# A small vision transformer tower: tokens in four tiles of four images x 32 tokens plus one tile of all late tokens

### What does this kernel compute?

```python
h = _L0_tok_ref(x, ...)             # 5 shifted copies, 16x16 patches: layer norm over 3840 numbers, then 3840 -> 192
h = concatenate([cls_tok, h], 1)    # 16 images x 37 tokens x 192
h = h + attn(layernorm(h), ...)     # q, k, v; rotary; causal softmax per head; 192 -> 192
h = h + ffn(layernorm(h), ...)      # top-2 of 8 experts of rank 16 added to q, k, v; full softmax per head; 192 -> 192
```

### What does the change do?

- A main tile holds 4 images x 32 slots (tokens 1 to 31 of each image and the class token). One more tile holds the last 5 tokens of all 16 images, 80 rows. Each layer has 5 token units in place of 8, and the loop has 14 steps in place of 18.
- Attention of a main tile multiplies values by block-diagonal probabilities of 4 images (128 x 128), which ScalarE writes from the transposed probabilities. In the causal layer a main tile needs only its own 32 keys; in the second layer it also needs the 5 late keys, and so the late unit's values, spread by a selection matmul.
- Late queries have an attention unit of their own: queries of all heads set block-wise, scores against all 37 keys, and a masked sum over heads after the product. In the first layer its result feeds the late token unit of the second layer, which has a step of its own without other attention work; in the second layer it comes last.
- Embedding: outer windows are scaled by gamma on ScalarE as they are cut to the high part; VectorE forms the low part from the loaded weights. The channel sums move from GpSimd to VectorE. First halves of the windows are issued ahead of second halves, and 16 windows of the second half are held back in place of 14. Tiles 2 to 4 wait for the whole second half.
- The matmuls that only kept TensorE running near the end, the softmax cut in three for the last unit, and 4 of the 13 warm-up matmuls are gone.

The core of the diff:

```diff
+MAIN = 4
+TILES = MAIN + 1
+SLOT = 32
+PER = IMG // MAIN
+NMAIN = SLOT - 1
+LEFT = SEQ - SLOT
+NLEFT = IMG * LEFT
...
+        vs = sb("vs", [P, MAIN, HEADS, 32])
...
+        pbd = spare[:, 0:16 * P].rearrange("p (g s i q) -> p g s i q", g=4, s=4, i=PER)
...
+        TOKENS = [(0, 0), (0, 1), (0, 2), (0, 3), (0, 4), (1, 0), (1, 1), (1, 4), (1, 2), (1, 3)]
+        ATTEND = [(0, 0), (0, 1), (0, 2), (0, 3), (0, 4), (1, 0), (1, 1), (1, 2), (1, 3), (1, 4)]
+        STEP = [1, 2, 3, 4, 5, 8, 9, 10, 11, 12]
+        STEPS = STEP[-1] + 2
...
-            nc.gpsimd.tensor_tensor(xsum[:], xin[:, 0], xin[:, 1], ALU.add).then_inc(channel_sums, 1)
-            pool.wait_ge(pixels_squared, 2)
-            nc.gpsimd.tensor_tensor(xsq[:, 1], xsq[:, 0], xsq[:, 1], ALU.add).then_inc(channel_sums, 1)
-            for h in range(2):
-                pool.wait_ge(d_x[2][h], 16)
+            nc.gpsimd.tensor_copy(mk[:, P:2 * P + SEQ], cn[:, C_MASK:C_LEFT]).then_inc(pool_filled, 1)
             pool.wait_ge(channel_sums, 1)
-            nc.gpsimd.tensor_tensor(xsum[:], xsum[:], xin[:, 2], ALU.add).then_inc(channel_sums, 1)
-            pool.wait_ge(pixels_squared, 3)
-            pool.wait_ge(channel_sums, 2)
-            nc.gpsimd.tensor_tensor(xsq[:, 1], xsq[:, 1], xsq[:, 0], ALU.add).then_inc(channel_sums, 1)
...
+            def outer_w_high(c):
+                if c == 0:
+                    act.wait_ge(d_gb, 16)
+                act.wait_ge(d_w[c][0], 16)
+                for k in range(4):
+                    nc.scalar.activation(ws[:, c, k, 0:DIM], win[:, c, k], ACT.Copy,
+                                         scale=gb[:, 10 * c + k, 0:1]).then_inc(outer_high, 1)
...
+            def pt_evac(m):
+                n = 3 if m < MAIN else 4
+                act.wait_ge(probs_cleared, 1)
+                act.wait_ge(probs_t, m + 1)
+                if m >= 1:
+                    act.wait_ge(attended, m)
+                src = bank[2].rearrange("p (g s q) -> p g s q", g=4, s=4)
+                for i in range(PER):
+                    own = slice(SLOT * i, SLOT * i + SLOT)
+                    e = nc.scalar.activation(pbd[own, 0:n, :, i, :], src[own, 0:n], ACT.Copy)
+                e.then_inc(probs_t_out, 1)
...
+            def outer_w_low(c):
+                for k in range(4):
+                    dve.wait_ge(outer_high, 4 * c + k + 1)
+                    for to, d in low_columns:
+                        m = nc.vector.scalar_tensor_tensor(ws[:, c, k, to], win[:, c, k, d], gb[:, 10 * c + k, 0:1],
+                                                           ws[:, c, k, d].bitcast(F32), ALU.mult, ALU.subtract)
+                m.then_inc(outer_low, 1)
...
+            outer_w_low(0)
+            scaled = scale_centre(0)
+            x_low(0)
+            add_centre(0, scaled)
+            x_low(1)
+            centre_w_low(0)
+            scaled = scale_centre(1)
+            outer_w_low(1)
+            add_centre(1, scaled)
+            pixels = add_pixels(1, None)
+            centre_w_low(1)
+            squares = mark(add_squares(1, None))
+            x_low(2)
+            outer_w_low(2)
+            dve.wait_ge(weight_sums, 1)
+            nc.vector.tensor_copy(rows[:], bank[4][:, 0:DIM]).then_inc(weight_sums_out, 1)
+            pixels = add_pixels(2, pixels)
+            add_squares(2, squares).then_inc(channel_sums, 1)
+            scaled = scale_centre(2)
+            add_centre(2, scaled)
+            centre_w_low(2)
...
+            def left_sum(m):
+                dve.wait_ge(attended, m + 1)
+                dve.wait_ge(projected, m)
+                for b in range(2):
+                    o = bank[3 - b][0:96].rearrange("p (i m) -> p i m", m=32)[:, :, 0:6 * LEFT].rearrange(
+                        "p i (h r) -> p i h r", h=6)
+                    masked = mark(nc.vector.tensor_tensor(diag[:, b], o, own_head, ALU.mult))
+                after(masked)
+                for b in range(2):
+                    last = nc.vector.tensor_reduce(oT[0:96, b, 0:NLEFT].rearrange("p (i r) -> p i r", r=LEFT),
+                                                   diag[:, b].rearrange("p i h r -> p i r h"), AX_X, ALU.add)
+                last.then_inc(left_summed, 1)
...
+                if n == 1:
+                    softmax_shift(a)
+                    rope(n)
+                    rotate_keys(n)
+                    divide(a)
+                    embed_low(1)
+                    after(token_scale(1))
+                    token(2)
+                    stats(2)
+                    normalise(2)
+                    x_rest(2)
+                    continue
...
+                if n == 6:
+                    left_sum(b)
+                    residual(b)
...
-            for _ in range(13):
+            for _ in range(9):
...
+                for i in range(PER):
+                    n = PER * t + i
+                    at = slice(i * k, i * k + k)
+                    for b in range(2):
+                        for r, e in ((0, None), (2, None), (1, 0), (1, 1)):
+                            s = 2 * b + (r == 2 if e is None else e)
+                            own = slice(32 * r, 32 * r + 32)
+                            q = qT[own, t, b, SLOT * i:SLOT * i + SLOT]
+                            if e is None:
+                                to, keys = score[32 * s:32 * s + 32, 0:2, at], kT[own, b:4:2, n, 0:k]
+                            else:
+                                to, keys = score[32 * s:32 * s + 32, 2, at], kT[own, 2 * e + b, n, 0:k]
+                            mm = pe.matmul(to, q, keys, start=not masked, stop=True,
+                                           tile_position=(32 * r, 32 * s), skip_group_check=True)
                 mm.then_inc(scores_ready, 1)
...
+                for b in range(2):
+                    for i in range(PER):
+                        g = PER * b + i
+                        for e in range(2):
+                            for t in range(MAIN):
+                                mm = pe.matmul(bank[0][32 * t:32 * t + 32, g * SEQ:g * SEQ + SEQ], qLbd[:, b, PER * t + i, :],
+                                               kT[:, 2 * e + b, PER * t + i, :], start=bool(layer) and e == 0, stop=(e == 1),
+                                               tile_position=(0, 32 * t), skip_group_check=True)
+                mm.then_inc(scores_ready, 1)
...
-            def attend_block(u, g):
-                c, k = g % 4, g // 4
-                for s in range(2):
-                    for i in range(2):
-                        mm = pe.matmul(bank[2 + i][32 * c:32 * c + 32, SLOT * k:SLOT * k + SLOT],
-                                       vs[SLOT * i:SLOT * i + SLOT, u % 3, 6 * s + g, :],
-                                       pT[SLOT * i:SLOT * i + SLOT, g, s, :],
-                                       start=(s == 0), stop=(s == 1), tile_position=(SLOT * i, 32 * c))
...
+                for b in range(2):
+                    for e in range(2):
+                        for r in range(3):
+                            h = 6 * b + 2 * r + e
+                            s, c = (2 * b + e, 2) if r == 1 else (2 * b + r // 2, e)
+                            to = bank[3][32 * r:32 * r + 32, P * b:P * b + P]
+                            mm = pe.matmul(to, vs[:, t, h, :], pbd[:, c, s].rearrange("p i q -> p (i q)"),
+                                           start=(e == 0), stop=(e == 1 and not layer), tile_position=(0, 32 * r),
+                                           skip_group_check=True)
+                            if layer:
+                                mm = pe.matmul(to, vlbd[:, t, h, :], pbd[:, 3, s].rearrange("p i q -> p (i q)"),
+                                               start=False, stop=(e == 1), tile_position=(0, 32 * r),
+                                               skip_group_check=True)
...
+                for b in range(2):
+                    for t in range(MAIN):
+                        to = bank[3 - b][0:96, t * P:(t + 1) * P]
+                        own = slice(96 * b, 96 * b + 96)
+                        pe.matmul(to, vp[:, layer, t, own], pbd[:, b, t].rearrange("p i q -> p (i q)"), start=True, stop=False)
+                        mm = pe.matmul(to, vlr[:, t, own], pbd[:, 2 + b, t].rearrange("p i q -> p (i q)"),
+                                       start=False, stop=True)
...
-            def stay_warm(n):
-                for _ in range(n):
-                    pe.matmul(bank[6][:, 0:4 * SEQ], identb, maskb, start=True, stop=True)
...
+                if b is not None:
+                    p_transpose(b, (0, 1))
+                if layer2:
+                    low_rank(n)
+                if n == TILES:
+                    left_rows(0, 0)
+                elif n == 8:
+                    left_rows(1, 0)
+                if b is not None:
+                    p_transpose(b, (2, 3))
+                if a is not None:
+                    scores(a)
```

(216 more changed lines are left out.)

875 lines of the change are left out of this document (431 added, 444 removed).

### What does the profiler show before the change?

The page is one execution under the profiler, slowest core; times in us unless marked ns, Lnnn a source line. Parts: engine busy times, 40 slices in busy tenths (PEclk is TensorE's granted clock), DMA queues, the critical chain, the costliest instruction groups (busy, mean ns, idle before and its releaser), DMA issues.

```text
span 187.9 us, 5544 instructions
## 1 busy us (share of the span) xinstructions
PE 167.5 (89%) x2202; PEld 146.7 (78%) x2202; DVE 144.0 (77%) x410; ACT 77.8 (41%) x242; POOL 49.1 (26%) x69
## 2 busy tenths in 40 slices
PE   7699978959999999889889899889898898988994
PEld 2589877548999997778778678879798797887974
DVE  6799999771133759999999999978879788796670
ACT  2783023130000115535534445465464654645541
POOL 8119956100301312425422314111211112110000
PEclk9999999995599999999999999999999999999999
DMA  5999400000000000000000000000000000000001
GB/s 188 359 415 448 203 0 0 3 0 0 0 3 2 0 3 0 0 5 3 0 3 2 5 0 3 3 3 0 5 23 3 21 21 3 24 0 26 21 5 45
DMA packets 3484, 8.70 MB, mean 46 GB/s; under 512 B 641, under 2 KB 1666, under 8 KB 3330
## 3 DMA queue, kind: packets, MB, share of 16 engines
q1 hardware_dynamic: 3314, 7.95, 11.0%
q10 hardware_dynamic: 144, 0.39, 0.7%
HBM read 7.56 MB, written 0.79 MB: 44 GB/s over the span
## 4 chain that ended last, share of the span: by engine, by line
PE 54%; DVE 33%; issue 7%; ACT 3%; DMA 2%; DVEq 0%
PE pso L932 6%; PE bank L1241 5%; PE ppt L932 5%; DVE wg L586 3%; PE ppt L1191 3%; PE bank L1143 3%; DVE xl L609 3%; DVE mx L740 2%; PE bank L1088 2%; PE bank L1093 2%; PE bank L1089 2%; PE bank L983 2%; DVE win L720 2%; DMA win<-in_tokw 2%; PE bank L1139 2%
## 5 line engine op out<-in xcount | busy, mean ns | idle before, releaser
L322 POOL TENSOR_TENSOR mv<-mv,cn 128x1 f32<-128x1 f32 x16 | 8.8, 550 | 58.9 <-DVE mv L679 58.9
L932 PE MATMUL pso<-xh,ws 128*128 128x240 f32 (+1 forms) x72 | 17.4, 355 | 3.4 <-DVE ws L601 2.0
L932 PEld LDWEIGHTS pso<-xh,ws 128*128 128x128 f32 x72 | 13.3, 218 | 5.4 <-issue 5.4
L932 PE MATMUL ppt<-xh,ws 128*128 128x240 f32 (+1 forms) x72 | 16.2, 336 | 0.0
L479 ACT ACTIVATE pT<-ppt 128x444 f32<-128x444 f32 x15 | 8.3, 553 | 19.0 <-PE ppt L1191 13.6
L1201 PE MATMUL ppt<-pT,vs 64*32 64x64 f32 x768 | 14.1, 221 | 2.2 <-ACT pT L479 2.1
L1201 PEld LDWEIGHTS ppt<-pT,vs 64*32 64x32 f32 x768 | 11.5, 105 | 4.4 <-ACT pT L479 3.5
L1191 PE MATMUL ppt<-cn,pr 128*128 128x128 f32 x90 | 14.0, 277 | 0.0
L472 ACT ACTIVATE pr<-pr 128x444 f32<-128x444 f32 x15 | 8.8, 587 | 11.8 <-DVE pr L742 11.8
L1241 PE MATMUL bank<-lws,oT 128*128 128x192 f32 x64 | 13.2, 328 | 0.1
L377 ACT ACTIVATE ws<-wg 128x512 fp32r<-128x512 f32 x6 | 3.8, 631 | 21.3 <-DVE wg L592 18.4
(11 more groups left out here) (205 smaller groups left out, 482.7 us busy)
## 6 DMA issues: line engine op xcount, KB each, us to landing
lws<-in_lw SPq DMA_DIRECT2D x1, 2124.0 KB, 14.5
xin<-in_x SPq DMA_DIRECT2D x6, 336.0 KB, 6.8
win<-in_tokw SPq DMA_DIRECT2D x3, 576.0 KB, 8.3
win<-in_tokw SPq DMA_DIRECT2D x2, 384.0 KB, 8.3
out<-hid SPq DMA_DIRECT2D x8, 96.0 KB, 1.6
win<-in_tokw ACTq DMA_DIRECT2D x1, 384.0 KB, 3.5
cn<-in_con SPq DMA_DIRECT2D x1, 326.0 KB, 8.5
gb<-in_tokgb SPq DMA_DIRECT2D x1, 30.0 KB, 3.1
```

What stands on the lines that cost most here:

```text
L322: nc.gpsimd.tensor_tensor(mv[:, u % 2, 3:4], mv[:, u % 2, 2:3], cn[:, C_HALF:C_HALF + 1], ALU.pow).then_inc(token_rstd, 1)
L932: mm = pe.matmul(patches(bank[2 * ih + b0], a), ws[:, c, k, part * P:(part + 1) * P], moving(v[:, c], a, half, ih), start=opens, stop=clos ...
```

### How fast was the old version?

| | before |
| --- | --- |
| time, median of 3 | 188.38 us |
| profiled execution: its own time | 189.72 us |
| profiled execution: span of the trace | 187.9 us |
| mean granted TensorE clock | 0.973 of full speed |
| TensorE matmul busy | 167.5 us (89%), 2202 instructions |
| TensorE weight load busy | 146.7 us (78%) |
| VectorE busy | 144.0 us (77%), 410 instructions |
| ScalarE busy | 77.8 us (41%), 242 instructions |
| GpSimd busy | 49.1 us (26%), 69 instructions |
| chain that ended last | TensorE 54%, VectorE 33%, issue 7%, ScalarE 3%, DMA 2% |

### Faster or slower?

New time over old: 1.035, so slower.

The changed kernel is slower: ratio 1.035 (95% interval 1.029 to 1.042) to the kernel before, about 194.8 us against 188.2. The median of all its executions is 198.86 us, since many of them ran at a still lower granted TensorE clock; ratios and medians here leave those out. The profiled execution took 194.07 us, its span 192.3 us, at a mean granted clock of 0.926 (before: 0.973).

The account below looks back on a forecast made before the run. Three stretches were taken to set the end: embedding, units bound by VectorE-TensorE hand-overs, and tail. First half near 44 us, first router near 90, last near 130, tail 33 to 34, end near 164; predicted 165, range 156 to 176.

Parts of the forecast that it names:

- Tail, 34 predicted: Last router to end: 16.5 us for two steps, two more at 6.5, late unit's sum and uncut softmax about 4.
- Layer two, 40 predicted: First to last router: four periods of 7.8 us give 31, the late unit adds about 9; last router near 130.
- the serial steps that the prediction named: In layer two, the late unit's 128 score instructions and serial attention, masked sum, projection and norm: about 9 us together.
- Embedding, 44 predicted: First half ends 10 us earlier, near 44 us, as channel sums leave GpSimd and VectorE's subtractions and scalings get shorter.
- TensorE had room: In the embedding's first half, TensorE's own work, 35 windows at 0.73 us, would allow an end near 44 us.
- To the first router, 46 predicted: Layer one after the embedding's first half: three units fewer save 21 us, waits and score matmuls add; first router near 90.
- Three periods fewer: In layer one, three token units fewer than the eight that took 63 us save 21 us.
- The wait of tiles 2 to 4 for the whole second half: Before layer one's later units, tiles 2 to 4 wait for the embedding's whole second half: about 3 us.
- The way to slower that the prediction named: Layers: TensorE at half clock adds about 3 us to each of 14 steps, some 200 to 210 us; slower 0.05.
- Small score matmuls: In layer one, they grow from 24 to 64 instructions at 18 ns, about 1 us.

### Why was the prediction wrong?

The prediction was 165 us and faster; the kernel became 3.5% slower, about 194.8 against 188.2 us.

**The main cause.** The packing saves work, and up to the last router it saves time: 28.6 us. But the main tiles of the second layer need the late keys (those of the last five tokens of each image), so their attention waits for the late unit, the tile that holds these tokens, and four of the five attention units of that layer run after the last router with no token work beneath them: 49.5 us of tail against 16.5. The steps there are so empty that the granted TensorE clock falls as well.

Three prices were measured in that tail or around it.

- *The order.* With the late keys left out of the main tiles, so that the order could be put right, the kernel took 18.0 us less in the right order than in the wrong one, at the same work (194.2 to 176.2). With the clock held up in both by filler, matmuls that only keep TensorE running, it took 10.0 us less (182.6 to 172.6).
- *The copies.* ScalarE writes each unit's transposed probabilities into a block-diagonal tile by four copies. With three of the four left out, the span fell by 10.4 us, 9.6 of it in the tail.
- *The clock.* With filler alone and nothing else changed, the span fell by 8.4 us and the kernel was 1% faster than before (185.8 us, ratio 0.990).

So the clock by itself is enough for the sign, though not it alone: the run with fewer copies (184.1 us) and that in the right order without the late keys (176.2) also came out below the kernel before. These prices overlap and are not to be added: 8 of the order's 18 us were the clock's. Only changes made one on top of the other add up: from 194.8 us, filler takes the kernel to 185.8, leaving the late keys out as well to 182.6, the right order as well to 172.6. The clock is then worth 9 us, the late keys' work 3, the order 10, and of the 7.6 us still missing to 165 the embedding had 5.4.

**The sum, term by term.** The prediction had 44 us for the embedding's first half, 46 to the first router, 40 to the last, 34 for the tail: 164. Measured: 49.4, 48.8, 44.6 and 49.5, together 192.3.

- *Tail, 34 predicted, 49.5 measured: the step that failed most.* It took the old tail of 16.5 us for two steps, added two at 6.5 us, and about 4 us for the late unit's sum and the softmax no longer cut. The number of steps was right, their price was not. From one unit's first copy to the next, the attention-only steps took 7.9, 8.2 and 9.4 us, no less than a full step of before (7.8): four copies of 0.59 us, 2.0 us of matmuls (3.7 at the lower clock), the copy of the result, the exponentials, then the division, one after the other. With the late keys left out and the clock held, steps took 6.4 and 6.7 us, so 6.5 would have been right without the late keys and at full clock. And the late unit at the end took some 15 us from its division at 175.0 to its residual at 190: four copies, 5.9 us of matmuls at about half clock (3.8 with filler), then 3.2 us of masked sums on VectorE. From its first copy to the end that was 14.8 us, where the last unit of before took 9.1.

  The copies cost about four times one copy, since a copy of a quarter of the partitions took as long as one of all: 588 ns for 512 elements and 481 for 384 on 32 partitions, against 553 ns for 444 elements on 128 partitions before. The Trainium skill's page VectorE: DVE Perf Modes, in the section on the TRN2 errata, gives 172 cycles plus one per element for a ScalarE copy from PSUM at 1.2 GHz; an estimate by it is 570 ns for 512 elements and 463 for 384. The trace agrees within 4%.
- *Layer two, 40 predicted, 44.6 measured.* The late unit was given 9 us. It costs that in the period of its attention alone (16.9 us against 7.8). Of the 4.6 us too little, 3.6 were the clock's: with filler the stretch took 41.0. Of the serial steps that the prediction named, the norm of the late token is not what makes the period long: with no token unit waiting for the result the period was still 15.6 us at full clock. What remains in TensorE's fixed order ahead of projections of the next unit are the late attention's matmuls (3.5 us at full clock), which wait for the copies, and the late unit's output projection, which waits for VectorE's masked sums (TensorE stood for 3.6 us there). That these make the period long is read from the trace and was not tried.
- *Embedding, 44 predicted, 49.4 measured.* The subtraction on VectorE became as short as forecast once GpSimd no longer summed channels (1824 to 846 ns; read from the two traces, as no run changed this alone). The step that failed is that TensorE had room. It counted 35 windows at 0.73 us, about 26. On the chain of waits of the kernel after, those 35 windows took 30 us, and what else TensorE does there (weight row sums, patch sums, spreads and transpositions) 11, after a start at 8.2 us when the first weights had landed. TensorE's busy time in the stretch is 45.3 of 49.4 us. Two more things were left out. One is the granted clock of 0.67, 0.50 and 0.80 that the kernel before had in the three windows from 40 to 55 us; by an estimate from these it cost up to 5 us, as much as the 4.4 us that the embedding gained. The other is a slow start: the first group of 20 weight sums took 2.09 us, the later ones 1.07. The change had dropped 4 of 13 warm-up matmuls ahead of it; that this is the reason was not tried, and the granted clock in the profile shows nothing there.
- *To the first router, 46 predicted, 48.8 measured.* Three periods fewer came out as said. The wait of tiles 2 to 4 for the whole second half ate the embedding's gain: the third token tile was formed at 69.5 us, against 68.1 before. With filler the stretch took 47.2 us, so 1.6 of the 2.8 us were the clock's.

**The way to slower that the prediction named** was the clock: half clock through the layers, 3 us in each of 14 steps, about 200 us. (On its own 164 us the 42 us give 206, and 216 without the embedding's gain, not 200 and 210.) It was given 0.05. The mechanism came: the granted clock fell in waits to 0.57 to 0.75 of full speed in three stretches, and holding it gave 8.4 us. It fell in some steps and not in all, so the price was a fifth of the 42 us named; yet the margin was thinner than thought, and it was enough. The two levels, 1.2 and 2.4 GHz, show in the same group of six attention matmuls: one group every 0.43 us late in the tail of the changed kernel, one every 0.22 us with filler. The Trainium skill's page TensorE: Matmul & The Clock Gate says of it, under What's actually happening, that "the default state is throttled, and activity releases the throttle"; the run with filler agrees, at 0.991 with nothing but added matmuls.

What stays open: no run changed the late attention's place in layer one, none put the copies on another engine, and none put the exponentials ahead of the copy of the result in ScalarE's order. So how much of the 10.4 us of copies is left once the order is right is not known, nor how much of a tail step is only that wait.

### What carries over to other kernels?

In a software pipeline, count the steps in which only one of its stages is left, and price each at the full latency of that stage's chain: fewer units do not help where a new dependence moves their work out from under the others. Here the dependence that a packing added between tiles was paid for in the tail, so read, from the trace before, what will run beneath the last units. And when a change removes TensorE work between waits, read the granted clock by stretch before judging the change; a few matmuls of filler tell in one run whether the clock or the work is at fault.

### What was not expected of the hardware?

Leaving out work did not shorten the kernel at all in one case: without the late keys the span was 192.5 us against 192.3, as the granted clock went from 0.926 to 0.862; with filler matmuls in both, the same omission gave 3.2 us.

Small score matmuls were cheaper apiece than predicted: 64 instructions of 32 x 32 took 0.75 us (62.22 to 62.97 us), 12 ns each, where 18 ns were assumed from 24 instructions in 0.43 us of the kernel before. But they were also narrower, 64 or 32 columns in place of 74, and by column the two come out alike, at 0.24 ns.
